# Both halves of the first feed-forward taken into the first attention and the first experts, with normalising by two-tensor instructions

**Profile.** The page is one execution under the profiler, slowest core; times in us unless marked ns, Lnnn a source line. Parts: engine busy times, 40 slices in busy tenths (PEclk is TensorE's granted clock), DMA queues, the critical chain, the costliest instruction groups (busy, mean ns, idle before and its releaser), DMA issues. The chain is left out here.

```text
span 818.1 us, 16674 instructions; the slowest of 8 cores (810.9 to 818.1 us)
## 1 busy us (share of the span) xinstructions
PE 675.4 (83%) x6792; PEld 453.2 (55%) x6792; DVE 478.2 (58%) x1096; ACT 303.5 (37%) x645; POOL 224.7 (27%) x195
## 2 busy tenths in 40 slices
PE   3599999855879999898797989658899549898887
PEld 2367767634747767677575546544555224454444
DVE  5367658457624353535364765354766438887965
ACT  1057566600034444343100322312132346475641
POOL 1222022314201020202000424002241138877550
PEclk9999999965899999999887999868999758899999
DMA  4710000001000000000000000000000033233100
GB/s 107 226 67 3 2 2 2 2 1 39 1 1 4 2 4 2 3 1 4 2 1 0 1 1 0 1 0 1 0 1 1 19 117 115 79 108 121 64 1 27
DMA packets 16236, 23.09 MB, mean 28 GB/s; under 512 B 1776, under 2 KB 12400, under 8 KB 16032
## 3 DMA queue, kind: packets, MB, share of 16 engines
q1 hardware_dynamic: 15104, 21.50, 8.7%
q10 hardware_dynamic: 1056, 0.52, 0.2%
HBM read 18.35 MB, written 3.67 MB: 27 GB/s over the span
## 5 line engine op out<-in xcount | busy, mean ns | idle before, releaser
L1904 POOL TENSOR_TENSOR att_w_fix<-att_miss,att_w 128x512 f32<-128x512 f32 x48 | 65.6, 1382 | 33.3 <-DVE att_w L1850 33.3
L962 POOL TENSOR_TENSOR ffn_hid<-ffn_hid,ffn_share 128x512 f32<-128x512 f32 x32 | 40.7, 1272 | 114.0 <-DVE ffn_hid L922 113.9
L976 ACT ACTIVATE ffn_th<-bank 128x512 f32<-128x512 f32 x36 | 21.6, 599 | 104.7 <-PE bank L1026 104.7
L1531 ACT ACTIVATE att_prob<-bank,att_low 128x256 f32<-128x256 f32 x128 | 50.2, 476 | 24.4 <-DVE att_low L1421 21.5
L843 PE MATMUL bank<-wt,ffn_own 128*128 128x128 f32 x256 | 45.5, 343 | 13.7 <-DVE ffn_own L765 13.7
L2075 PE MATMUL bank<-att_q_rows,att_k_rows 72*128 72x256 bf16 x256 | 41.1, 296 | 18.8 <-DVE att_miss L1839 9.2
L1421 DVE TENSOR_REDUCE att_low<-bank 128x4 f32<-128x1024 f32 x32 | 39.2, 1224 | 28.8 <-PE bank L1608 28.7
L2294 POOL TENSOR_TENSOR att_moved<-att_masked,att_low 128x408 f32<-128x408 f32 x16 | 13.9, 869 | 141.1 <-DVE att_low L2245 141.1
L843 PEld LDWEIGHTS bank<-wt,ffn_own 128*128 128x128 f32 x256 | 41.2, 248 | 19.5 <-DVE ffn_own L765 18.2
L920 DVE SCALAR_TENSOR_TENSOR ffn_hid<-ffn_th,bank 128x512 f32<-128x512 f32 x36 | 24.6, 685 | 45.8 <-ACT ffn_th L976 45.7
L2111 PE MATMUL bank<-att_w,att_v 128*32 128x256 f32 x256 | 47.4, 409 | 2.1 <-POOL att_w_fix L1904 1.3
(11 more groups left out here) (322 smaller groups left out, 1504.6 us busy)
## 6 DMA issues: line engine op xcount, KB each, us to landing
att_q_rows<-parts_dram SPq DMA_DIRECT2D x48, 96.0 KB
att_k_rows<-parts_dram SPq DMA_DIRECT2D x48, 96.0 KB
parts_dram<-att_parts SPq DMA_DIRECT2D x8, 384.0 KB, 2.8
wqkv<-in_L_attn_w_qkv_dram SPq DMA_DIRECT2D x1, 1536.0 KB, 11.6
const<-in_const_dram SPq DMA_DIRECT2D x1, 588.0 KB, 5.3
wd<-in_L_ffn_Wd_dram SPq DMA_DIRECT2D x1, 576.0 KB, 9.0
ffn_raw_int<-in_ffn_w_dram SPq DMA_DIRECT2D x1, 576.0 KB, 4.4
x_all<-in_L_attn_x_dram ACTq DMA_DIRECT2D x2, 256.0 KB, 4.6
```

Source lines behind the costliest of these rows:

```text
L962: pool.tensor_tensor(h, h, share[:, j % 2, :], ALU.mult).then_inc(hid_ready.sem, 1)
L1531: last = act.activation(prob[:, u % 2, two, half, :], unit_b[u % 2][:, half, two, :], ACT.Exp, bias=low[:, u % 2, 2 * half + two:2 * half ...
L1904: pool.tensor_tensor(flat(w_fix[:, place % 4]), miss[:, n % 4, :], flat(w[:, n % 6]), ALU.mult).then_inc(w_pool.sem, 1)
```

**Timings so far.**

| | us |
|---|---|
| median of 3 runs (lowest to highest) | 820.18 (817.07 to 821.44) |
| profiled execution, its time | 820.06 |
| its span, slowest core (all cores) | 818.1 (810.9 to 818.1) |
| stage 0, first feed-forward | 0 to 21.5 |
| stage 1, first attention: first TensorE work, first row maximum (DVE L1421) | 22.5, 43.6 |
| stage 2, feed-forward again: first TensorE work, first product added into `x` | 168.4, 173.7 to 174.4 |
| stage 3, first experts: end of the last sum into `x` (DVE L779) | 224.4 |
| stage 4: first TensorE work | 225.2 |
| POOL in stage 3 after the clear of `q_spread`: L799, L719, L721, then L723, L725 | 0.84, 0.53, 1.08, 3.13, 1.17 |
| one feed-forward sum on DVE (L636, L640, L643) | 0.68, 0.43, 0.69 |

**Reference program.**

```python
x = L0_attn_x
x = x + 0.5 * _L0_ffn_ref(_layernorm(x), L0_ffn_weights, L0_ffn_scale, L0_ffn_bias)      # stage 0
x = x + _L0_attn_ref(_layernorm(x), ...)                # stage 1: 16 heads of 8, relative positions
x = x + 0.5 * _L0_ffn_ref(_layernorm(x), ...)           # stage 2: the same weights again
x = x + 0.5 * _L1_ffn_ref(_layernorm(x), gate_w, expert_w)   # stage 3: 8 experts, the best one
...                                                     # stages 4 to 11

def _L0_ffn_ref(x, weights, scale, bias):
    w = (weights >= 0.0) * 2.0 - 1.0
    return clip((x @ w.T) * scale + bias, -100, 100)

def _L1_ffn_ref(x, gate_w, expert_w):
    onehot = one_hot(argmax(x @ gate_w.T), 8)
    return x + sum over e of onehot[e] * (x @ expert_w[e].T)
```

**Change tried.** Stages 0 and 2 no longer exist as blocks. The first feed-forward, both turns of it, is written into the prologue of the first attention, on four banks; there the repeated queries get a bank each (`rq_b`), and the value projection goes ahead of the first scores. The second feed-forward's first 4 tiles are done within the attention's last turn, with the routing of the first experts' first turn; its other 4 tiles within the first experts' first turn. The scaling of later weights on POOL and ACT moves from the attention's last turn to the one before. In the experts' stage POOL's clears come after the next stage's `xn`. The normalising is by `scalar_tensor_tensor` (two tensor operands) in place of `tensor_scalar`, in all stages, with one step fewer in a row in its statistics.

```diff
-STAGES = list(range(12))
+STAGES = [1] + list(range(3, 12))
...
 def norm_stats(...)
-    ch.did(dve.tensor_tensor(ln["mv"][:, :, 0:2], ln["stats"][:, :, 1:3], ln["stats"][:, :, 4:6], ALU.add))
     ch.did(dve.tensor_tensor(ln["apart"], ln["stats"][:, :, 1], ln["stats"][:, :, 4], ALU.subtract))
+    ch.did(dve.tensor_tensor(ln["mv"][:, :, 0], ln["stats"][:, :, 2], ln["stats"][:, :, 5], ALU.add))
     ch.settle()
...
 def norm_apply(...)
-        dve.tensor_scalar(ln["xn"][:, k, :], x[:, k, :], ln["mean"][:, k:k + 1], ln["rstd"][:, k:k + 1],
-                          ALU.subtract, ALU.mult).then_inc(ln["xn_ready"].sem, 1)
+        dve.scalar_tensor_tensor(out=ln["xn"][:, k, :], in0=x[:, k, :], scalar=ln["mean"][:, k:k + 1],
+                                 in1=ln["rstd"][:, k:k + 1].broadcast_to([P, P]), op0=ALU.subtract, op1=ALU.mult).then_inc(ln["xn_ready"].sem, 1)
...
+class Clipped:
+    def x_in(self, act, t):
+        act.wait_ge(self.xT_ps.sem, 1)
+        act.copy(self.g["ffn_xT"][:, t, :], self.misc[:, :]).then_inc(self.xT_ready.sem, 1)
+    def product(self, pe, t):
+        pe.wait_ge(self.xT_ready.sem, 1)
+        for k in range(4):
+            last = pe.matmul(self.prod[:, k * P:(k + 1) * P], self.g["ffn_xT"][:, t, k * P:(k + 1) * P], self.g["wt"][:, WF0, :], ...)
+        last.then_inc(self.y_ps.sem, 1)
+    def add(self, dve, t):
+        ...   # bias, clip, x += 0.5 * y: the three instructions of ffn0
...
 ffn1, DVE, after the product of expert e
+                        if nxt is not None and clipped:
+                            if e == 0:
+                                norm_stats(dve, g, before, None, nxt)
+                            if e == 1:
+                                norm_apply(dve, g, before, None, nxt)
+                            if e == 3:
+                                half.add(dve, nxt)
+                                norm_stats(dve, g, ln, nxt)
+                            if e == 4:
+                                norm_apply(dve, g, ln, nxt)
+                            continue
...
+                    if nxt is not None and clipped:
+                        way.route(dve, use(nxt))
+                        way.choice_in(dve, use(nxt), nxt)
...
 ffn1, POOL
+                if clear:
+                    norm_pool(pool, g, ln, None)
+                    pool.wait_ge(ln["next"]["xn_ready"].sem, HANDED)
                 for a in clear:
                     pool.memset(a[:, :], 0.0)
...
 ffn1, PE, after the sums of expert e
+                        if nxt is not None and clipped:
+                            if e == 1:
+                                turn_next(pe, g, before, misc, half.xT_ps)
+                            if e == 2:
+                                half.product(pe, nxt)
+                            if e == 5:
+                                turn_tokens(pe, g, ln, misc, way.xT_ps, nxt)
+                            if e == 6:
+                                way.gates(pe, use(nxt), nxt)
+                            if e == 7:
+                                way.turn_choice(pe, use(nxt))
...
 att0, DVE, last turn, after unit u
+                            if u == 0:
+                                norm_stats(dve, g, ln, None)
+                            if u == 1:
+                                norm_apply(dve, g, ln, None)
+                            if u == 4:
+                                halved.add(dve, 0)
+                            if u == 5:
+                                norm_stats(dve, g, again, None)
+                            if u == 6:
+                                norm_apply(dve, g, again, None)
...
 att0, DVE, ahead of the turns
+                for half in range(2):
+                    dve.wait_ge(x_loaded[half].sem, 16)
+                    norm_stats(dve, g, norm_f[half], None, half)
+                norm_apply(dve, g, norm_f[0], None, 0)
+                dve.wait_ge(loaded.sem, 16 * len(early))
+                first_weights(dve, g, weights)
+                norm_apply(dve, g, norm_f[1], None, 1)
+                next_weights(dve, g, next_loaded, len(next_late), scaled)
+                first[0].add(dve, 0)
+                norm_stats(dve, g, handed_on, None, 0)
+                dve.wait_ge(first[0].xT_ps.sem, 1)
+                norm_apply(dve, g, handed_on, None, 0)
+                first[1].add(dve, 1)
                 dve.memset(v[:, 1, :, :], 0.0).then_inc(s["cleared"].sem, 1)
...
                 copy_odd(NB * UNITS - 1)
+                way.route(dve, 0)
+                way.choice_in(dve, 0, 0)
                 divide(NB - 1)
...
 att0, PE
 def repeated_queries(t, w):
+                    dst = rq_b[w] if t == 0 else misc        # and no wait on the reader when t == 0
...
+                            if u == 2:
+                                turn_next(pe, g, ln, misc, halved.xT_ps)
+                            if u == 3:
+                                halved.product(pe, 0)
+                            if u == 6:
+                                turn_next(pe, g, again, misc, way.xT_ps)
+                            if u == 7:
+                                way.gates(pe, 0, 0)
...
+                turn_next(pe, g, norm_f[0], bank[0], first[0].xT_ps)
+                turn_next(pe, g, norm_f[1], bank[1], first[1].xT_ps)
+                pe.wait_ge(weights.sem, 2)
+                first[0].product(pe, 0)
+                first[1].product(pe, 1)
                 tokens(0)
                 pe.wait_ge(scaled.sem, 6)
                 project(0)
                 for w in range(4):
                     repeated_queries(0, w)
+                project_values(0)
+                pe.wait_ge(first[1].chain.sem, 1)
                 scores(0, 0)
-                project_values(0)
```

More of the change, by code:

```diff
@@ L140, in network @@
         power = sb("power", [P, HANDED])
+        eps = sb("eps", [P, HANDED])
         scale_rows = sb("scale_rows", [P, P])
@@ L167, in network @@
         g["c"] = c
-        stored, next_loaded, rest_loaded = Signal(nc, "stored"), Signal(nc, "next_loaded"), Signal(nc, "rest_loaded")
+        stored, rest_loaded = Signal(nc, "stored"), Signal(nc, "rest_loaded")
         at = CONST_AT["pick_expert"][0]
@@ L185, in network @@
             with nc.cleanup_on_exit():
[L186 to L191, removed]
+                if n == 1:
+                    att0(nc, g, NB, names[n], True, early, next_late, rest_late, rest_loaded)
                 elif n == 3:
-                    ffn1(nc, g, NB, names[n], True, (g["q_spread"], g["prob_spread"]), last_late)
+                    ffn1(nc, g, NB, names[n], True, (g["q_spread"], g["prob_spread"]), last_late, clipped=True)
                 else:
@@ L306, in norm_parts, with next_parts @@
     return ln
+def next_parts(nc, g, sb, pre):
+    n = HANDED
+    return {
+        "n": n, "first": 0, "stats": sb(pre + "stats", [P, n, 6]), "mv": sb(pre + "mv", [P, n, 2]), "apart": sb(pre + "apart", [P, n]),
+        "mean": sb(pre + "mean", [P, n]), "var": sb(pre + "var", [P, n]), "rstd": sb(pre + "rstd", [P, n]), "xn": g["xn"], "x_done": None, "next": None,
+        "var_ready": Signal(nc, pre + "var_ready"), "rstd_ready": Signal(nc, pre + "rstd_ready"),
+        "xn_ready": Signal(nc, pre + "xn_ready", n), "steps": Signal(nc, pre + "norm_steps", n + 5),
+    }
 def norm_of(ln, t):
@@ L313, in norm_of, with norm_stats @@
     return (None, t) if t < ln["first"] else (ln, t - ln["first"])
-def norm_stats(dve, g, ln, t):
-    x_of = 0 if t is None else t
+def norm_stats(dve, g, ln, t, x_next=0):
+    x_of = x_next if t is None else t
     ln, t = norm_of(ln, t)
@@ L329, in norm_stats, with norm_apply @@
     ch.settle()
-    ch.did(dve.tensor_tensor(ln["mv"][:, :, 0:2], ln["stats"][:, :, 1:3], ln["stats"][:, :, 4:6], ALU.add))
     ch.did(dve.tensor_tensor(ln["apart"][:, :], ln["stats"][:, :, 1], ln["stats"][:, :, 4], ALU.subtract))
+    ch.did(dve.tensor_tensor(ln["mv"][:, :, 0], ln["stats"][:, :, 2], ln["stats"][:, :, 5], ALU.add))
     ch.settle()
[L333 to L336, removed]
+    ch.did(dve.tensor_tensor(ln["mv"][:, :, 1], ln["apart"][:, :], ln["apart"][:, :], ALU.mult))
+    ch.did(dve.scalar_tensor_tensor(out=ln["mv"][:, :, 0], in0=ln["mv"][:, :, 0], scalar=1.0 / P, in1=g["eps"][:, 0:n], op0=ALU.mult, op1=ALU.add))
+    ch.did(dve.scalar_tensor_tensor(out=ln["mean"][:, :], in0=ln["apart"][:, :], scalar=0.5, in1=ln["stats"][:, :, 4], op0=ALU.mult, op1=ALU.add))
     ch.settle()
     ch.end()
-    dve.tensor_scalar(ln["var"][:, :], ln["var"][:, :], 1.0 / P, EPS, ALU.mult, ALU.add).then_inc(ln["var_ready"].sem, 1)
-def norm_apply(dve, g, ln, t):
-    x_of = 0 if t is None else t
+    dve.scalar_tensor_tensor(out=ln["var"][:, :], in0=ln["mv"][:, :, 1], scalar=0.25, in1=ln["mv"][:, :, 0], op0=ALU.mult, op1=ALU.add).then_inc(ln["var_ready"].sem, 1)
+def norm_apply(dve, g, ln, t, x_next=0):
+    x_of = x_next if t is None else t
     ln, t = norm_of(ln, t)
@@ L403, in turn_next @@
```

(132 more changed lines are left out.)

10 lines of the change are left out of this document (6 added, 4 removed).

**Estimate beforehand.** Chains of small steps, each engine waiting for the last, were taken to bound the kernel where the change acts. The terms -11 - 17 + 3.5 - 8.3 + 8 + 7 + 2 gave -15.8: likeliest 804 us, range 795 to 813.

**Outcome.** New time over old: 0.9707, so faster.

The changed kernel took 797.78 us (median of four runs, 796.19 to 861.54; before, 820.81 in the same comparison): ratio 0.9707, 95% interval 0.9674 to 0.974. In some executions the cores of a die show a lower granted clock (about 0.88 in place of 0.91 in the mean) and run longer, so all ratios are over the other executions, none is given where too few are left, and single cores are read only where they kept their clock. The profiled execution took 798.42 us, its slowest core 796.4, all cores 784.0 to 796.4.

The account below looks back on a forecast made before the run.

Parts of the forecast that it names:

- the shorter statistics: In the normalising: one step fewer in its statistics may give 1 us more saving, beyond the sum of -15.8.
- the later stages: Stage 4 to the end: forecast +2 for TensorE starting again from idle and -1 for the statistics.
- The prologue: Start to the attention's first row maximum: a bank for each block of repeated queries saves 11 us.
- the first scores: In the prologue: first scores at about 30 to 31 us in place of 39.90, 9 us saved.
- the faster pace: In the prologue: TensorE already at its faster pace for the first units, 2 us more saved.
- The second feed-forward: Between the attention's last sum and the experts' first work: of 18.8 us about 2 remain, -17.
- the attention's fuller last turn: Attention's last turn takes in about 5 us of DVE and 2.6 us of TensorE work, growing by 3.5.
- a normalising no longer held: Experts: the normalising that stood 9.45 us beside POOL's clear, 1.12 undisturbed, is freed, -8.3.
- the longer first turn: Experts' first turn holds product, sum, second normalising and routing in a row, +8.
- POOL's tail: End of the experts' stage: POOL's late work needs 13.7 us where 7.0 remain, so POOL finishes last, +7.
- The restart from idle: After the experts' stage: TensorE starts again from idle because POOL finishes last, +2.

**Why the prediction was right, and which terms were off.**

The time was forecast at 804 us (795 to 813) and came to 797.8: the direction and the range held, and about 5 us of saving were missed on the slowest core's trace (21.7 measured; 15.8 summed, 16.8 with the shorter statistics). No miss hid another: every section up to stage 4 came out better than forecast on that core, and only the later stages, at +1.7 for +1, a little worse.

The main cause of the outcome is the removal of three waits of one engine for another, of about equal worth. TensorE and DVE no longer alternate over one PSUM bank, where TensorE's results land, in the prologue; the second feed-forward is no longer a block between two stage ends; and DVE's normalising in the experts is no longer held beside POOL's clear. By the cores' median span in one profiled execution of each kernel, 814.3 us before and 789.7 after, the first is worth 8.2 us (797.9 with the queries back in one bank), the second 6.3 (796.0 with the block back), and the third 6.6 (807.7 in the kernel before with only the normalising changed); that is 21.1 of the 24.6 us, if they may be added. By section, the prologue lost 13.7 us on the slowest core (first row maximum 43.6 to 29.9), and the 18.8 us between the attention's last sum and the experts' first work shrank to 1.3. Against that stand 2.1 us in the attention's turns, 5.7 in the experts and 1.7 behind them.

- The prologue was forecast at -11: a bank for each block of queries, at 2.08 us a block or less, and TensorE at its faster pace by the first units. It came to -13.7, the largest miss on the slowest cores. The mechanism was right: with the blocks back in one bank the first row maximum fell back by 10 us, to 40.1, and the kernel took 804.75. The mis-sized part is the pace: without pauses TensorE sped up within the blocks (granted clock 0.50 until 24 us, 0.99 after), so that 16 matmuls took 4.58 us where 8.3 was the bound. So the first scores came 12.0 us earlier where 9 were forecast, and the faster pace behind them gave 1.7 where 2 were.
- The second feed-forward was forecast at -17, and at +3.5 for the attention's fuller last turn: -17.5 and +2.1 came. But its net worth is smaller than these two show, since the experts' first turn takes up the rest. With it as a block again, stage 4 began only 7.4 us later on one core, 6.5 in medians.
- In the experts the forecast was -8.3 for a normalising no longer held, +8 for the longer first turn and +7 for POOL's tail, +6.7 in sum; +5.7 came (medians of the cores: +3.5). The first two terms held: with the second feed-forward as a block again, the first turn, up to its sum into `x`, took 17.5 us (median) where it took 26.9 before, so 9.4 less, and 25.6 in the changed kernel, so 8.1 more. The mis-sized term is POOL's tail: from the last sum to stage 4 it is 5.86 us where it was 0.86, so +5.0 (medians: +4.8). The sum of POOL's work was right, 13.5 us, but 8.7 us were left for it behind the normalising (187.27 to 196.01) where the forecast counted 7.0.
- What the forecast did not ask is which part of the change frees the normalising. Two do so, each by itself. With the two-tensor form and the shorter statistics alone in the old kernel, the clear where it was, four normalising instructions took 1.14 us beside the clear in place of 9.45, and the time was 815.27 us against 824.89 (ratio 0.9907). With the one-tensor form in the changed kernel, where the clear comes late, the ratio to before was 0.9722 (0.9678 to 0.9766), which takes in the changed kernel's 0.9707.
- So the clear's late place bought nothing here that the form did not, and it costs the tail: POOL ends 4.75 us after the last sum. With the clear alone put back, stage 3 took 40.2 us in place of 44.7. With the scaling put ahead too it took 42.4 to 44.2: DVE's routing, 0.19 us an instruction, then stood 3.76 us beside POOL's cast and scaling.
- The restart from idle was forecast at +2. From stage 4's first matmul to its first keys it is 8.8 us (201.87 to 210.66) where it was 7.9 (225.25 to 233.15): +0.9. The shorter statistics, put at 1 us, took 0.2 us off the 18.8 us with two normalisings in them when the normalising alone was changed. From stage 4's first matmul to the end the cores scatter, from 585.5 to 592.9 before and from 583.5 to 594.5 after, and what of the eight-core difference of -3.1 is real stays open.

What holds DVE beside POOL differs by the instruction on either side: the clear, which only writes, held `tensor_scalar` (9.45 us for four, in place of 1.12) and not `scalar_tensor_tensor` (1.14); the scaling, which reads, held `tensor_tensor` on two SBUF operands (1.00 us in the kernel before and 2.37 with the form alone, in place of 0.19; 3.76 where a cast came just ahead of it). The Trainium skill, page "SBUF — State Buffer", section "Who interferes with whom", says that a DVE instruction with two SBUF inputs contends with a GpSimd instruction that reads SBUF and not with one that only writes it, and that `tensor_scalar` can run in a mode that takes the shared ports. The traces agree on both counts, with the numbers just given; by that rule the form alone frees the normalising, which the forecast did not consider.

**What to carry to other kernels.**

Two engines alternating over one PSUM bank can cost more than the waits in the rows: here TensorE also stayed at a granted clock of 0.50 for as long as they alternated, so price the removal at the faster pace too. When a block is dissolved into its neighbours, its length is not the saving; 6.5 of 18.9 us were, because its chain came back inside the next stage. Work put on POOL is placed by what DVE runs beside it: here a clear lay beside two-tensor instructions at no cost and a scaling that reads SBUF did not, and what is pushed to the end of a stage must fit before the last sum.

**What the runs showed of the hardware.**

Three of the changed kernel's eight cores ended the attention 5 us later than the others (160.4 to 160.9 against 154.7 to 155.7) with the same work. Windows of core 1 and then core 3 (columns: window, its length, busy time and instructions of PE, PEld, DVE, ACT, POOL, granted clock, DMA share, GB/s):

```profile
140.00:145.00 5.00, 3.43 (x23) 2.67 (x24) 4.00 (x9) 4.13 (x11) 0.00 (x0) 0.95 0.00 0
145.00:150.00 5.00, 4.19 (x20) 3.80 (x20) 1.20 (x3) 0.68 (x2) 0.00 (x0) 0.50 0.00 0
150.00:155.00 5.00, 4.98 (x52) 2.75 (x56) 0.96 (x6) 0.00 (x0) 0.00 (x0) 0.52 0.00 0
```

```profile
140.00:145.00 5.00, 3.42 (x27) 2.66 (x25) 3.62 (x9) 3.70 (x9) 0.00 (x0) 1.00 0.00 0
145.00:150.00 5.00, 4.17 (x63) 3.24 (x66) 2.05 (x8) 0.59 (x1) 0.00 (x0) 1.00 0.00 0
150.00:155.00 5.00, 3.40 (x34) 1.87 (x26) 1.49 (x4) 0.96 (x2) 0.00 (x0) 1.00 0.01 3
```

With TensorE busy for 3.4 of 5 us on both, the one core's granted clock fell to 0.50 (1.2 GHz of 2.4) for the next ten microseconds and the other's did not. The kernel before ended this stage on all cores within 2.6 us of each other. The late end goes with the fuller last turn: with the clear alone put back 4 of 8 cores took 4.5 us longer over the turns than the rest, with the one-tensor form 3 of 8, with the queries in one bank 3 of 8 by 3 us; with the second feed-forward as a block again, none of the six cores with a mean clock above 0.90 did. What decides between two cores with the same work stays open.

In the kernel before, `tensor_scalar` was held not for one POOL instruction but over several in a row: its four instructions from 189.91 ended at 199.36, while POOL ran a clear of 6.93 us, two of 0.84 and 0.53 and a cast of 1.08 without a gap.

In the kernel before, the record of granted clock does not show the pace of the first stages: it stands at 1.00 over the first 44 us, where four matmuls of 128 x 256 took 2.08 us, against 1.03 from 53.72 us on. In the changed kernel it does: 0.50 from 20 to 24 us, with four such matmuls in 2.04 us.
